# A broadcast of bias rows in two transfers, and the output bias added later

## The chip, the cores and the metric

The kernel runs on one Trainium2 chip, the same program on each of its 8 cores, and each core works on its own share of the batch. The cores exchange nothing. The time is that of the slowest core, in microseconds (us); a smaller one is better. A core has five engines with queues of their own: TensorE (PE in the profile, its weight loads PEld), VectorE (DVE), ScalarE (ACT), GpSimd (POOL) and SyncE (SP), and 16 DMA engines that serve all queues. Engines wait for each other on semaphores only, and each works through its own list in the order in which it is written.

## The reference

Two conditioned attention layers run one after the other over x of 32 sequences x 128 positions x 512 features; each adds its result to x. Cut to what matters:

```python
# layer 0 (linear attention); layer 1 differs in q, k, v only: softmax(q k^T) v
xn = layernorm(x, norm_scale, norm_bias)
q, k, v = xn @ Wq + bq, xn @ Wk + bk, xn @ Wv + bv
k = where(mask, -inf, k); v = where(mask, 0, v)
y = softmax(q, features) @ (softmax(k, positions)^T @ v)      # per head, 16 heads of 32
scale, shift = split(silu(cond) @ film_emb_W + film_emb_b)    # "the embedding": 1024 x 1024
h = layernorm(y, film_norm_scale, film_norm_bias) * (1 + scale) + shift
x = x + silu(h) @ film_out_W + film_out_b                     # film_out_b: the output bias
```

The four bias rows of this case are `bv` of layer 0, `v_b` of layer 1, and the output biases of the two layers. Each has 512 floats that are added along the feature axis, so every one of 128 partitions needs a copy.

## The kernel before

Each core has 4 sequences, worked on as two pairs. A unit `u` is one pair in one layer: units 0 and 1 are the pairs of layer 0, units 2 and 3 those of layer 1, and `s` is the sequence within a pair. Weights are split into an upper and a lower part (`w_hi` rounded by ScalarE, `w_lo` the difference, by VectorE or GpSimd), and every product is the sum of three matmuls. The order on every engine is written out by hand at the end of its block; nothing reorders it.

**The stream.** 32 pieces of 512 KB (each half a weight matrix, `w`, or one eighth of an embedding matrix, `e`) come through a ring of four buffers, `raw`. SyncE issues piece i into buffer i mod 4 once piece i-4 has been used up (`load`, L330 to L333): a weight piece when its lower part is formed, an embedding piece when TensorE has multiplied it. The order is: K, Q, V of layer 0 (pieces 0 to 5), its embedding (6 to 13), its output matrix (14, 15), then the same for layer 1 (16 to 31). TensorE takes the embedding two pieces at a time, `embed(n, k)` (L1010), placed between other work.

**The four bias rows** lie side by side in `wide` (128 x 4 x 512 floats; the tile is called wide_rows). ScalarE issues their one broadcast, 1 MB, behind the rounding of the two V pieces of layer 0 (L661), with semaphore `wide_in`. VectorE reads row 0 or 1 when it empties the V product (`v_read_out`, L1304); GpSimd reads row 2 or 3 when it adds the output bias to the residual (`bias_res`, L410), which VectorE later adds the output product to (`out_add`, L1413).

**GpSimd's list** (from L461) around the change: both lower parts of V (`lower(0, VW, .)`, L431, two subtractions each), `root` (1/sqrt of the variance, for unit 1), `k_scale` of pair 0, `bias_res(0)`, `bias_res(1)`, then a wait for the embedding's scale and shift (`film_done`), the lower parts of layer 0's output matrix, `y_root(0, .)`, the lower parts of layer 1's K matrix (`lower(1, KW, 0)` and `(1, KW, 1)`), `k_scale` of pair 1, `root(2, .)`, and after a wait for `xlo_done` the lower part `lower(1, QW, 1)`.

**VectorE beside it**: for unit 0, `z_form` (L1392, out of PSUM), `u_form` (L1401) and `u_lower` (L1410, its output is called u_lo), which read and write SBUF alone; then `k_sums` of pair 1, `out_add(0, 0)`, `x_stats(2, 0)`, `out_add(0, 1)`, `x_stats(2, 1)`. The last four give GpSimd's `root(2, .)` its input, whose result ScalarE's `x_norm(2, .)` (L529) takes, and TensorE's `turn_x(2, .)` (L766, into bank_b) waits for that: here layer 1 begins.

The functions that the change touches, and what calls them:

Of the kernel before, what the change touches and what calls it, by code (L numbers as in the profile page):

```python
# [27 lines left out]
P = 128  # L28
B, T, D, E = 32, 128, 512, 1024
# [43 lines left out]
def layer(u):  # L73
    return u // PAIRS


def pair(u):
    return u % PAIRS


def need(eng, sem, count):

    if count > 0:
        eng.wait_ge(sem, count)
# [14 lines left out]
def build():  # L99
    nc = bass.Bass("TRN2", target_bir_lowering=False)  # L100

    def dram(name, shape, dt=F32, kind="ExternalInput"):
        return nc.dram_tensor(name, shape, dt, kind=kind).ap()
# [7 lines left out]
    wide_dram = dram("wide", [4, D])  # L111
    out_dram = dram("out", [PAIRS, T, 2, D], kind="ExternalOutput")

    with ExitStack() as ctx:
        def sb(name, shape, dt=F32, c=ctx):
            return c.enter_context(nc.sbuf_tensor(name, shape, dt))

        def sem(name):
            return ctx.enter_context(nc.semaphore(name))
# [11 lines left out]
        wide = sb("wide_rows", [P, 4, D])  # L131
# [99 lines left out]
        def v_bank(u, s):  # L231
            return bank_t[:, 1] if layer(u) == 1 and s == 1 else bank_a[:, s]
# [25 lines left out]


        x_in = [sem(f"x_in{p}") for p in range(PAIRS)]  # L260
        x_second_in, zero_set = sem("x_second_in"), sem("zero_set")
        x_shift_done, y_shift_done = sem("x_shift_done"), sem("y_shift_done")
        ring_in = [sem(f"ring_in{r}") for r in range(RING)]
        (cols_in, rows_in, mask_cols_in, mask_row_in, wide_in, k_spread_in, q_spread_in, stored) = [
# [32 lines left out]
        def slot_of(i):  # L297
            return i % RING

        def loaded(eng, i):  # L300

            eng.wait_ge(ring_in[slot_of(i)], 16 * (i // RING + 1))
# [13 lines left out]
        def piece_used(eng, i):  # L316
            if PIECES[i][0] == "w":
                lower_ready(eng, i)
            else:
                _, n, k = PIECES[i]  # L320
                eng.wait_ge(emb_used, (EC * n + k) // 2 + 1)
# [62 lines left out]
        def _(pool):  # L384
            def root(u, s):

                need(pool, x_normed, 2 * (u - 1) + s + 1)
                pool.wait_ge(moments_done, 2 * u + s + 1)
                nc.gpsimd.tensor_tensor(out=rstd[:, s:s + 1], in0=moments[:, s, 1:2], in1=eps[:, 0:1], op=ALU.add).then_inc(eps_added, 1)
                pool.wait_ge(eps_added, 2 * u + s + 1)  # L390
                nc.gpsimd.tensor_tensor(out=rstd[:, s:s + 1], in0=rstd[:, s:s + 1], in1=power[:, 0:1], op=ALU.pow).then_inc(rstd_done, 1)
                if u > 0:
                    pool.wait_ge(rstd_done, 2 * u + s + 1)
                    nc.gpsimd.tensor_scalar(x_shift[:, s:s + 1], moments[:, s, 0:1], rstd[:, s:s + 1], -1.0,
                                            ALU.mult, ALU.mult).then_inc(x_shift_done, 1)

            def y_root(u, s):
                need(pool, y_normed, 2 * (u - 1) + s + 1)
                pool.wait_ge(y_moments_done, 2 * u + s + 1)
                nc.gpsimd.tensor_tensor(out=y_rstd[:, s:s + 1], in0=y_moments[:, s, 1:2], in1=eps[:, 0:1],  # L400
                                        op=ALU.add).then_inc(y_eps, 1)
                pool.wait_ge(y_eps, 2 * u + s + 1)
                nc.gpsimd.tensor_tensor(out=y_rstd[:, s:s + 1], in0=y_rstd[:, s:s + 1], in1=power[:, 0:1],
                                        op=ALU.pow).then_inc(y_rstd_done, 1)
                if u < UNITS - 1:
                    pool.wait_ge(y_rstd_done, 2 * u + s + 1)
                    nc.gpsimd.tensor_scalar(y_shift[:, s:s + 1], y_moments[:, s, 0:1], y_rstd[:, s:s + 1], -1.0,  # L407
                                            ALU.mult, ALU.mult).then_inc(y_shift_done, 1)

            def bias_res(u):  # L410

                pool.wait_ge(x_normed, 2 * u + 2)
                if u == 0:
                    pool.wait_ge(wide_in, 16)
                n = 2 + layer(u)
                for s in range(2):
                    nc.gpsimd.tensor_tensor(out=res[:, pair(u), s], in0=res[:, pair(u), s], in1=wide[:, n], op=ALU.add).then_inc(res_biased, 1)  # L417

            def k_scale(p, h):
                pool.wait_ge(k_inverted, 2 * p + h + 1)  # L420
                part = k_exp[:, 2 * h:2 * h + 2].rearrange("p c s t -> p (c s) t")
                nc.gpsimd.tensor_tensor(out=part, in0=part,
                                        in1=k_inv[:, 4 * h:4 * h + 4].unsqueeze(2).broadcast_to([P, 4, T]),
                                        op=ALU.mult).then_inc(k_scaled, 1)

            def lower(n, m, h):

                i = PLACE["w", n, m, h]
                pool.wait_ge(w_upper, UPPERS.index(i) + 1)
                for j in range(2):  # L430
                    nc.gpsimd.tensor_tensor(out=w_lo[:, m, 2 * h + j], in0=raw[:, slot_of(i), j * D:(j + 1) * D],  # L431
                                            in1=w_hi[:, m, 2 * h + j].bitcast(F32), op=ALU.subtract).then_inc(w_lower_p, 1)
# [33 lines left out]
            root(1, 1)  # L466
            k_scale(0, 0)
            k_scale(0, 1)
            bias_res(0)
            bias_res(1)  # L470
            pool.wait_ge(film_done, 1)
            lower(0, OW, 0)
            lower(0, OW, 1)
# [1 line left out]
            y_root(0, 0)  # L475
            y_root(0, 1)
            lower(1, KW, 0)
            lower(1, KW, 1)
            k_scale(1, 0)
            k_scale(1, 1)  # L480
            root(2, 0)
            root(2, 1)
            pool.wait_ge(xlo_done, 6)
            lower(1, QW, 1)
            y_root(1, 0)
            y_root(1, 1)
            bias_res(2)
            v_mask(0, 0)
            root(3, 0)
# [15 lines left out]
        def _(act):  # L505
            def upper(n, m, h):

                i = PLACE["w", n, m, h]
                loaded(act, i)
                if n == 1:  # L510

                    act.wait_ge((k_done, q_done, v_done, out_done)[m], 2 * PAIRS)
                nc.scalar.copy(w_hi[:, m, 2 * h:2 * h + 2].rearrange("p c d -> p (c d)"), raw[:, slot_of(i)]).then_inc(w_upper, 1)  # L513
# [29 lines left out]
            def k_expose(p, h):  # L543
                act.wait_ge(k_shifted, k_count(p, h))
                nc.scalar.activation(k_exp[:, 2 * h:2 * h + 2], k_exp[:, 2 * h:2 * h + 2], ACT.Exp).then_inc(k_exped, 1)
# [111 lines left out]
            for c in range(C):  # L657
                clear_wide(q_wide[:, 1, c])
            upper(0, VW, 0)
            upper(0, VW, 1)  # L660
            act.dma_start(wide[:].rearrange("p n d -> p (n d)"),  # L661
                          wide_dram.rearrange("(a n) d -> a (n d)", a=1).broadcast_to([P, 4 * D])).then_inc(wide_in, 16)
            k_expose(0, 0)
            k_expose(0, 1)
            offsets_upper()
# [10 lines left out]
            copy_embedding(0)  # L676
            upper(0, OW, 0)
            upper(0, OW, 1)
            act.wait_ge(rows_done, 3)
            act.wait_ge(mask_rows_done, 1)  # L680
            act.wait_ge(counted, 1)
# [70 lines left out]
        def _(pe):  # L752
# [268 lines left out]
            def k1(p, h):  # L1021
                if p == 0:
                    pe.wait_ge(v_read, 2 * PAIRS)
                    weights_ready(pe, 1, KW)
                else:
                    pe.wait_ge(exp_done, 8 * p + h - 3)
                for f in (2 * h, 2 * h + 1):
                    _, last = by_columns(bank_a, KW, f, True, PAIRS + p if f == 0 else None)
                last.then_inc(k_done, 1)

            def q1(p, h):
                if p == 0:
                    weights_ready(pe, 1, QW)
                else:
                    pe.wait_ge(exp_done, 8 * p + h - 1)
                for f in (2 * h, 2 * h + 1):
                    _, last = by_columns(bank_b, QW, f, True)
                last.then_inc(q_done, 1)
# [176 lines left out]
        def _(dve):  # L1215
# [88 lines left out]
            def v_read_out(u, s):  # L1304
                dve.wait_ge(v_done, 2 * u + s + 1)
                bias = wide[:, layer(u)]
                if layer(u) == 0:
                    need(dve, kv_done, 2 * (u - 1) + s + 1)
                    nc.vector.tensor_tensor(out=v0[:, s], in0=v_bank(u, s), in1=bias, op=ALU.add).then_inc(v_read, 1)
                else:  # L1310
                    dve.wait_ge(v_cleared, 1)
                    need(dve, pv_done, 8 * pair(u))
                    nc.vector.tensor_tensor(out=v1[:, s, 0:H, 0:DH], in0=v_bank(u, s).rearrange("p (h d) -> p h d", h=H),  # L1313
                                            in1=bias.rearrange("p (h d) -> p h d", h=H), op=ALU.add).then_inc(v_read, 1)
# [359 lines left out]
```

## Time and profile before

| | |
|---|---|
| time, median of 3 runs | 186.27 us (185.01 to 186.54) |
| the profiled execution's own time | 184.46 us |
| its span on the slowest core (core 5) | 182.9 us |
| spans of all cores | 179.5 us (core 4) to 182.9 us |
| granted TensorE clock | core 5: 0.989; the others: 0.998 to 1.000 |
| busy on core 5 | PE 171.1 us, DVE 121.7, ACT 85.4, POOL 61.7 |
| bias rows: the broadcast | 1024.0 KB, 8.7 us from issue to landing |
| pieces of the stream | 512.0 KB each, 5.7 us (median) from issue to landing |

The span runs from a core's first to its last instruction; the time of an execution has 1.56 us more than the slowest span here. The profiled execution was 1.81 us faster than the median of the runs. An engine is busy while an instruction runs on it; a wait stands in square brackets behind the instruction that ended it, with the releaser. The granted clock is TensorE's: 1.0 is 2.4 GHz, 0.5 is 1.2 GHz.

### The profile page before, as it was taken

What the parts mean: (1) busy time and instruction counts of PE and PEld (TensorE: products, weight loads), DVE (VectorE), ACT (ScalarE), POOL (GpSimd) and SP (SyncE); (2) the same over time, 40 slices, a digit from 0 to 9 for tenths busy, and PEclk for the clock granted to TensorE, in tenths of its full rate; (3) what the DMA queues carried; (4) which work ended last, traced back from release to release, by engine and by line L of the source; (5) the groups of instructions that cost most, each with busy time, mean ns of one, the idle gap of its engine ahead of it and who ended that gap; (6) DMA issues with size and microseconds to landing.
All of it is one profiled execution on the core that took longest, in us unless ns stands there. A gap on an engine that the chain in (4) does not pass through costs nothing.

```text
span 182.9 us, 3626 instructions; the slowest of 8 cores (179.5 to 182.9 us)
## 1 busy us (share of the span) xinstructions
PE 171.1 (94%) x1104; PEld 140.2 (77%) x1104; DVE 121.7 (67%) x281; ACT 85.4 (47%) x130; POOL 61.7 (34%) x98
## 2 busy tenths in 40 slices
PE   5889999599997999899999999999999999999893
PEld 5889757377985788789697587789999757879681
DVE  5679899555486996799597497503328896034781
ACT  4789927065667282951452042656134400535250
POOL 7600398900298634050632221037261202001100
PEclk9999999879999999999999999999999999999999
DMA  5896899578533410307786890000004370100013
GB/s 137 254 288 197 250 256 276 200 245 216 231 111 124 161 68 0 113 5 254 205 238 234 167 271 20 0 0 4 0 0 115 70 163 2 57 4 0 0 61 115
DMA packets 12477, 23.37 MB, mean 128 GB/s; under 512 B 1189, under 2 KB 7333, under 8 KB 12330
## 3 DMA queue, kind: packets, MB, share of 16 engines
q1 hardware_dynamic: 12024, 22.04, 40.6%
q10 hardware_dynamic: 434, 1.10, 2.6%
q8 instruction: 9, 0.15, 0.3%
q14 instruction: 10, 0.08, 0.2%
HBM read 18.94 MB, written 1.05 MB: 109 GB/s over the span
## 4 chain that ended last, share of the span: by engine, by line
PE 55%; DVE 11%; issue 9%; ACT 8%; DMA 8%; POOL 5%; ACTq 1%; DVEq 1%; POOLq 0%; SPq 0%
PE bank_a L827 6%; PE bank_b L827 6%; DMA raw<-stream 4%; DMA cols_sb<-cols 4%; PE bank_y L1103 4%; POOL w_lo L431 4%; PE bank_t L1010 4%; PE bank_b L1078 3%; PE bank_a L1078 3%; PE bank_t L1103 3%; PE bank_y L989 2%; PE bank_y L956 2%; ACT q_wide L637 2%; ACT w_hi L513 2%; DVE yz L1392 2%
## 5 line engine op out<-in xcount | busy, mean ns | idle before, releaser
L431 POOL TENSOR_TENSOR w_lo<-raw,w_hi 128x512 fp32r<-128x512 f32 x18 | 23.3, 1324 | 38.4 <-ACT w_hi L513 20.7
L513 ACT CAST w_hi<-raw 128x1024 fp32r<-128x1024 f32 x16 | 16.2, 1044 | 3.5 <-DMA raw<-stream 2.3
L437 POOL TENSOR_TENSOR v<-v,cols_sb 128x512 f32<-128x512 f32 x4 | 4.5, 1118 | 27.6 <-DVE v L1313 27.6
L827 PE MATMUL bank_a<-xT_hi,w_hi 128*128 128x256 f32 x48 | 12.5, 293 | 0.2 <-issue 0.2
L1392 DVE TENSOR_SCALAR yz<-bank_y,film 128x128 f32<-128x128 f32 x28 | 9.5, 405 | 4.4 <-PE bank_y L956 4.4
L827 PE MATMUL bank_a<-xT_hi,w_lo 128*128 128x256 f32 x48 | 12.0, 283 | 0.0
L621 ACT ACTIVATE prob<-bank_a,score_off 128x512 f32<-128x512 f32 x8 | 5.4, 687 | 13.6 <-PE bank_a L1082 13.6
L400 POOL TENSOR_TENSOR y_rstd<-y_moments,eps 128x1 f32<-128x1 f32 x8 | 1.6, 196 | 27.5 <-DVE y_moments L1378 27.5
L417 POOL TENSOR_TENSOR res<-res,wide_rows 128x512 f32<-128x512 f32 x8 | 10.5, 1334 | 0.0
L1010 PE MATMUL bank_t<-raw,cond_pad 128*32 128x512 f32 x64 | 8.5, 615 | 2.0 <-DMA raw<-stream 2.0
L1366 DVE RECIPROCAL y_sum<-bank_y 128x16 f32<-128x16 f32 (+1 forms) x5 | 1.2, 236 | 13.4 <-PE bank_y L1103 13.4
L827 PEld LDWEIGHTS bank_a<-xT_hi,w_hi 128*128 128x128 f32 x48 | 9.2, 191 | 1.2 <-issue 1.2
L756 PE MATMUL bank_a<-ident 128*128 128x128 f32 x56 | 8.1, 313 | 1.9 <-POOL ident L447 1.9
L756 PEld LDWEIGHTS bank_a<-ident 128*128 128x128 f32 x56 | 7.8, 227 | 1.9 <-issue 1.9
L1329 DVE SCALAR_TENSOR_TENSOR kT<-bank_a,cols_sb,kT 128x256 fp32r<-128x256 f32 x8 | 3.5, 481 | 8.6 <-ACT kT L601 8.6
L827 PEld LDWEIGHTS bank_a<-xT_hi,w_lo 128*128 128x128 f32 x48 | 9.2, 191 | 0.0
L595 ACT CAST u_hi<-yz 128x512 fp32r<-128x512 f32 (+1 forms) x10 | 5.3, 535 | 8.2 <-DVE yz L1401 8.2
L534 ACT ACTIVATE yz<-yz,y_shift,y_rstd 128x512 f32<-128x512 f32 x6 | 4.9, 815 | 8.7 <-POOL y_shift L407 8.7
L1103 PE MATMUL bank_y<-v,prob 128*128 128x99 f32 x64 | 8.7, 279 | 0.0
L621 ACT ACTIVATE prob<-bank_b,score_off 128x512 f32<-128x512 f32 x8 | 5.5, 689 | 6.8 <-PE bank_b L1082 6.8
L1260 DVE TENSOR_TENSOR w_lo<-raw,w_hi 128x1024 fp32r<-128x1024 f32 x7 | 8.5, 1253 | 0.0
L1103 PE MATMUL bank_t<-v,prob 128*128 128x99 f32 x64 | 8.2, 276 | 0.0
(240 smaller groups left out, 498.9 us busy)
## 6 DMA issues: line engine op xcount, KB each, us to landing
raw<-stream SPq DMA_DIRECT2D x32, 512.0 KB, 5.7
q_wide<-qT SPq DMA_DIRECT2D x8, 256.0 KB, 5.3
wide_rows<-wide ACTq DMA_DIRECT2D x1, 1024.0 KB, 8.7
k_wide<-kT SPq DMA_DIRECT2D x8, 128.0 KB, 2.9
out<-res SPq DMA_DIRECT2D x4, 256.0 KB, 2.0
res<-x SPq DMA_DIRECT2D x2, 256.0 KB, 3.4
res<-x SPq DMA_DIRECT2D x1, 512.0 KB, 10.3
cols_sb<-cols ACTq DMA_DIRECT2D x1, 46.0 KB, 7.4
```

The source lines that it names most:

```text
L417: nc.gpsimd.tensor_tensor(out=res[:, pair(u), s], in0=res[:, pair(u), s], in1=wide[:, n], op=ALU.add).then_inc(res_biased, 1)
L431: nc.gpsimd.tensor_tensor(out=w_lo[:, m, 2 * h + j], in0=raw[:, slot_of(i), j * D:(j + 1) * D], in1=w_hi[:, m, 2 * h + j].bitcast(F32), op ...
L513: nc.scalar.copy(w_hi[:, m, 2 * h:2 * h + 2].rearrange("p c d -> p (c d)"), raw[:, slot_of(i)]).then_inc(w_upper, 1)
L595: nc.scalar.copy(u_hi[:, s, at], z[:, s, at]).then_inc(uhi_done, 1)
L621: nc.scalar.activation(prob[:, n % 4].rearrange("p h t -> p (h t)"), chunk_bank[n % 4], ACT.Exp, bias=score_off[:, k:k + 1]).then_inc(exp_ ...
L756: nc.tensor.matmul(bank_a[:, 1, 0:P], ident[:], ident[:], start=True, stop=True)
L827: return nc.tensor.matmul(out, w[:, m, c, f * P:(f + 1) * P], x[:, c].rearrange("p s t -> p (s t)"), start=start, stop=stop)
L1010: last = nc.tensor.matmul(bank_t[tile * DH:(tile + 1) * DH, 0], cond_pad[:, k + j, :], raw[:, slot_of(pieces[j]), h * D:(h + 1) * D], star ...
L1078: nc.tensor.matmul(bank, kT[:, ks, c, s, :], q_wide[:, qs, c, s].rearrange("p h t -> p (h t)"), start=(k == 0), stop=False)
L1103: last = nc.tensor.matmul(bank[:, c // 2, k * V1:(k + WIDE) * V1], prob[:, n % 4, h, :], v1[:, s, c * HC + h:c * HC + h + WIDE, :].rearran ...
L1260: nc.vector.tensor_tensor(out=w_lo[:, m, 2 * h:2 * h + 2].rearrange("p c d -> p (c d)"), in0=raw[:, slot_of(i)], in1=w_hi[:, m, 2 * h:2 * ...
L1392: last = nc.vector.tensor_scalar(z[:, s, c], z_bank(u, s, c), film[:, layer(u), 0, c, n:n + 1], film[:, layer(u), 1, c, n:n + 1], ALU.mult ...
```

## The change

The broadcast becomes two. Row 0 (layer 0's V bias, 256 KB) is still issued where the four were; rows 1 to 3 (768 KB) are issued by ScalarE behind the rounding of layer 0's output matrix, with a semaphore of their own, `wide_rest_in`. GpSimd's two additions `bias_res(0)` and `bias_res(1)` move down its list, since their row now comes later: the first between the two lower parts of layer 1's K matrix, the second behind `root(2, .)`. VectorE's layer-1 `v_read_out` waits for the second transfer too.

```diff
@@ GpSimd, bias_res
                 if u == 0:
-                    pool.wait_ge(wide_in, 16)
+                    pool.wait_ge(wide_rest_in, 16)
@@ GpSimd, the list
             k_scale(0, 0)
             k_scale(0, 1)
-            bias_res(0)
-            bias_res(1)
             pool.wait_ge(film_done, 1)
             lower(0, OW, 0)
             lower(0, OW, 1)
...
             lower(1, KW, 0)
+            bias_res(0)
             lower(1, KW, 1)
             k_scale(1, 0)
             k_scale(1, 1)
             root(2, 0)
             root(2, 1)
+            bias_res(1)
             pool.wait_ge(xlo_done, 6)
             lower(1, QW, 1)
@@ ScalarE, the list
             upper(0, VW, 1)
-            act.dma_start(wide[:].rearrange("p n d -> p (n d)"),
-                          wide_dram.rearrange("(a n) d -> a (n d)", a=1).broadcast_to([P, 4 * D])).then_inc(wide_in, 16)
+            act.dma_start(wide[:, 0], wide_dram[0:1].broadcast_to([P, D])).then_inc(wide_in, 16)
...
             upper(0, OW, 1)
+            act.dma_start(wide[:, 1:4].rearrange("p n d -> p (n d)"),
+                          wide_dram[1:4].rearrange("(a n) d -> a (n d)", a=1).broadcast_to([P, 3 * D])).then_inc(wide_rest_in, 16)
@@ VectorE, v_read_out of layer 1
                     dve.wait_ge(v_cleared, 1)
+                    dve.wait_ge(wide_rest_in, 16)
```

On ScalarE, L513 rounds weight pieces (`upper`), here the two of V; L545 is `k_expose` of pair 0.

```order
 L637 ACTIVATE q_wide<-zero 128x1024 x4
 L513 CAST w_hi<-raw 128x1024 x2
-L661 DMA wide_rows<-wide 128x2048
+L661 DMA wide_rows<-wide 128x512
 L545 ACTIVATE k_exp<-k_exp 128x512 x2
 L632 CAST rows_hi<-rows_raw 64x512
```

The early transfer shrinks to a quarter at the same place; the other three rows follow twelve rows further down, behind the two L513 of layer 0's output matrix.

On GpSimd, behind `y_root(0, .)` (L403, L407), the four subtractions L431 are `lower(1, KW, .)`, and L417 is `bias_res(0)`.

```order
 L403 TENSOR_TENSOR y_rstd<-y_rstd,power 128x1
 L407 TENSOR_SCALAR y_shift<-y_moments,y_rstd 128x1
-L431 TENSOR_TENSOR w_lo<-raw,w_hi 128x512 x4
+L431 TENSOR_TENSOR w_lo<-raw,w_hi 128x512 x2
+L417 TENSOR_TENSOR res<-res,wide_rows 128x512 x2
+L431 TENSOR_TENSOR w_lo<-raw,w_hi 128x512 x2
 L422 TENSOR_TENSOR k_exp<-k_exp,k_inv 128x512 x2
```

The second two subtractions of K now come two additions later, while the `k_scale` (L422) that follows waits for VectorE as before.

On GpSimd, behind `root(2, .)` (L391, L394), ahead of `lower(1, QW, 1)` (L431), L417 is `bias_res(1)`.

```order
 L391 TENSOR_TENSOR rstd<-rstd,power 128x1
 L394 TENSOR_SCALAR x_shift<-moments,rstd 128x1
+L417 TENSOR_TENSOR res<-res,wide_rows 128x512 x2
 L431 TENSOR_TENSOR w_lo<-raw,w_hi 128x512 x2
 L400 TENSOR_TENSOR y_rstd<-y_moments,eps 128x1
```

Two additions stand where GpSimd waited for `xlo_done`; above, in the stretch behind `k_scale` of pair 0, four are gone.

## Rows read from the trace of the kernel before

**Rows 1.** TensorE's waits on cores 1, 4, 5: us in total, times, longest.

```profile
core 1 of [0, 1, 2, 3, 4, 5, 6, 7], span 181.3 us
PE bank_t L1010 <- DMA raw<-stream: 1.6, 3, 1.2
...
core 4 of [0, 1, 2, 3, 4, 5, 6, 7], span 179.5 us
PE bank_t L1010 <- DMA raw<-stream: 0.5, 1, 0.5
...
core 5 of [0, 1, 2, 3, 4, 5, 6, 7], span 182.9 us
PE bank_t L1010 <- DMA raw<-stream: 2.0, 1, 2.0
...
PE bank_b L766 <- ACT xt L529: 0.5, 1, 0.5
```

**Rows 2.** Chain of waits, core 5: start us, us, what.

```profile
26.50 7.59 DMA raw<-stream
```

**Rows 3.** TensorE's timeline, core 5: start us, us, instruction, [idle before <-releaser].

```profile
34.23 1.07 PE L1010 MATMUL bank_t<-raw,cond_pad 128*32 128x512 f32 x8 [2.01 <-DMA raw<-stream]
...
39.74 1.09 PE L928 MATMUL bank_a<-ident,q_exp 128*128 128x128 f32 x8
```

**Rows 4.** The same two places on core 4.

```profile
32.45 1.07 PE L1010 MATMUL bank_t<-raw,cond_pad 128*32 128x512 f32 x8 [0.51 <-DMA raw<-stream]
...
36.34 0.87 PE L928 MATMUL bank_a<-ident,q_exp 128*128 128x128 f32 x6
```

**Rows 5.** One window, core 5: busy per engine, then PEclk, DMA share, GB/s.

```profile
36.00:37.00 1.00, 1.00 (x7) 1.00 (x6) 0.00 (x0) 0.42 (x1) 0.88 (x1) 0.50 0.44 37
```

**Rows 6.** DMA by queue, 24 to 26 us (q10: ScalarE's, q1: SyncE's): packets, MB, share.

```profile
q10 hardware_dynamic: 65, 0.53, 104.7%
q1 hardware_dynamic: 2, 0.00, 0.1%
```

**Rows 7.** Landing times: the page's row of the broadcast, and L333, the stream.

```profile
wide_rows<-wide ACTq DMA_DIRECT2D x1, 1024.0 KB, 8.7
...
DMA to landing us min/median/max: 3.2/5.7/9.7
```

**Rows 8.** ScalarE, core 5: `upper(1, KW, .)`, `y_norm(0, 0)`; later `x_norm(2, 1)`.

```profile
52.36 2.00 ACT L513 CAST w_hi<-raw 128x1024 fp32r<-128x1024 f32 x2 [1.20 <-PE bank_a L839]
55.60 0.81 ACT L534 ACTIVATE yz<-yz,y_shift,y_rstd 128x512 f32<-128x512 f32 x1 [1.24 <-POOL y_shift L407]
...
73.73 0.81 ACT L529 ACTIVATE xt<-res,x_shift,rstd 128x512 f32<-128x512 f32 x1 [0.15 <-POOL x_shift L394]
```

**Rows 9.** GpSimd's timeline, core 5, 60 to 70 us.

```profile
60.48 1.75 POOL L431 TENSOR_TENSOR w_lo<-raw,w_hi 128x512 fp32r<-128x512 f32 x1
...
66.99 2.04 POOL L422 TENSOR_TENSOR k_exp<-k_exp,k_inv 128x512 f32<-128x512 f32 x2 [4.76 <-DVE k_inv L1292]
```

**Rows 10.** VectorE's timeline, core 5, 59 to 66 us.

```profile
59.97 1.10 DVE L1401 SCALAR_TENSOR_TENSOR yz<-z_tanh,yz 128x512 f32<-128x512 f32 x1
...
62.36 0.69 DVE L1410 TENSOR_TENSOR u_lo<-yz,u_hi 128x512 fp32r<-128x512 f32 x1
63.27 0.69 DVE L1401 SCALAR_TENSOR_TENSOR yz<-z_tanh,yz 128x512 f32<-128x512 f32 x1 [0.23 <-ACT z_tanh L589]
```

**Rows 11.** VectorE's waits, core 5, 56 to 76 us.

```profile
DVE v L1309 <- PE bank_a L790: 1.0, 1, 1.0
```

**Rows 12.** VectorE's timeline, core 5, 144 to 146 us.

```profile
144.56 0.68 DVE L1401 SCALAR_TENSOR_TENSOR yz<-z_tanh,yz 128x512 f32<-128x512 f32 x1
145.16 1.53 DVE L1410 TENSOR_TENSOR u_lo<-yz,u_hi 128x512 fp32r<-128x512 f32 x1
```

**Rows 13.** GpSimd in the same stretch.

```profile
144.79 1.35 POOL L437 TENSOR_TENSOR v<-v,cols_sb 128x512 f32<-128x512 f32 x1 [7.05 <-DVE v L1313]
```

**Rows 14.** GpSimd's L431, all: count, ns min/median/max, first and last start us.

```profile
L431 POOL TENSOR_TENSOR w_lo<-raw,w_hi x18: 1270/1288/1749, 21.2 to 128.0; 128x512 fp32r<-128x512 f32 x18
```

More of the change, by code:

```diff
@@ L260, in build @@
         x_in = [sem(f"x_in{p}") for p in range(PAIRS)]
-        x_second_in, zero_set = sem("x_second_in"), sem("zero_set")
+        x_second_in, zero_set, wide_rest_in = sem("x_second_in"), sem("zero_set"), sem("wide_rest_in")
         x_shift_done, y_shift_done = sem("x_shift_done"), sem("y_shift_done")
```

## The prediction, written before the run

> **What bounds the kernel now.** I began with TensorE's waits on each core, because a core's end follows TensorE's list. The first row to look at is the wait for the stream at L1010, the embedding: 2.0 us on core 5, the slowest, 1.6 on core 1 and 0.5 on core 4, the fastest [rows 1]. A second wait, 0.5 us at bank_b, is the start of layer 1 [rows 1].
>
> The chain of waits, read next, shows what the 2.0 us consist of: a piece issued at 26.50 lands 7.59 us later [rows 2], and TensorE, out of work 2.01 us before, starts at 34.23 [rows 3]. Landings of the stream take 3.2 us at best and 5.7 in the median [rows 7]. The cause is in DMA by queue: from 24 to 26 us ScalarE's queue, in which the 1 MB broadcast of the bias rows is the only transfer, moves 0.53 MB, and the stream's queue 0.00 [rows 6].
>
> The wait has a second price on core 5. From 36 to 37 us the granted clock is 0.50, that is 1.2 GHz, after TensorE stood still for 2.01 us [rows 5, 3]. From the start of that embedding step to the start of `turn_q` (L928) core 5 needs 39.74 - 34.23 = 5.51 us, core 4 needs 36.34 - 32.45 = 3.89 for the same work [rows 3, 4]: the lower clock cost 1.6 us.
>
> Last I read VectorE and GpSimd around the two places where the additions now stand [rows 9 to 14]: instructions there lengthen each other.
>
> **The early transfer.** It loses 0.75 of its 1 MB. At the 0.53 MB in 2 us of rows 6 that is 2.8 us of the DMA engines. The wait is 2.0, so the piece should be there in time. A check from the other side: issued at 26.50 as before (its issue hangs on GpSimd's lower part of V, which is not touched) and landing in the best time, 3.2, it is there at 29.7, and TensorE wants it at 34.23 - 2.01 = 32.2. Without these waits core 1 would end at 181.3 - 1.6 = 179.7, core 4 at 179.5 - 0.5 = 179.0, core 5 at 182.9 - 2.0 - 1.6 = 179.3 [rows 1], and the other five between the first two. The slowest core goes from 182.9 to 179.7: **-3.2**. Below, the bound is no gain at all (a rival). Of core 1's 1.6 us only 1.2 are its longest wait [rows 1]; the other 0.4 are waits for later pieces, whose issue follows TensorE itself and which may stay. I take half: **+0.2**, bounds 0 and 0.4.
>
> **The late transfer** moves 0.75 MB, again some 2.8 us of the DMA engines, beside the two K pieces of layer 1. ScalarE rounds those only when a product of TensorE is done (1.20 idle, released by PE), and behind them it idles another 1.24 us before `y_norm(0, 0)` [rows 8]. So the pieces may come late by about that much unnoticed. I cost it at 0. If the cover is gone, `y_norm` and TensorE's `turn_y` behind it come up to 2.8 - 1.2 = 1.6 late. `bias_res(0)` wants the rows at about 60.48 - 1.29 = 59.2, and the issue stands three clears and 1.20 us of idle time ahead of 52.36, so 8.0 us or more before that [rows 8, 9]; three quarters of the 8.7 us that the full broadcast took [rows 7] are 6.5: in time. VectorE's added wait in layer 1's `v_read_out` stands later still: 0. The extra issue on ScalarE hides in the same 1.20 us of idle time.
>
> **Four additions leave GpSimd's list behind `k_scale` of pair 0.** What follows there is a wait for the embedding, so this gains 0.
>
> **`bias_res(0)` between the two lower parts of K** is the term that costs. The additions have the size of the subtractions (128 x 512; 1.29 us in the median, rows 14) and take the time slots of `lower(1, KW, 1)`; this one now begins where GpSimd used to end, at 60.48 + 1.75 = 62.2 [rows 9], and runs for two instructions. GpSimd itself has room: it idles 4.76 us before the next `k_scale` [rows 9], and SyncE's piece that waits for this lower part is wanted much later. But VectorE starts `u_lower(0, 0)` at 62.36 and `u_form(0, 1)` at 63.27, each 0.69 us [rows 10], on tiles in SBUF alone, and until now GpSimd was silent then.
>
> What that does can be read in two ways. Either an instruction lengthens by a share: L1401 at 59.97, with GpSimd busy, took 1.10 instead of 0.69 [rows 10], 0.41 more; two of them make 0.8. Or the later one waits until the earlier one has ended: at 144.79 GpSimd's L437 begins inside VectorE's L1401, which keeps its 0.68; the L1410 that begins at 145.16 takes 1.53 and ends 0.55 behind L437's end (146.69 against 146.14) [rows 12, 13]. Here GpSimd, waiting, got its turn between two instructions of VectorE. The 1.10 fits this too: L1401 ends at 61.07, some 0.55 behind 60.5, where one GpSimd instruction gives way to the next, and that next one ends 1.16 later, at 62.23 [rows 9, 10]. I take the second reading, as the only one that explains both numbers. Then GpSimd's first subtraction runs from 62.2 to 63.5, `u_lower` ends at 64.0; the second subtraction, waiting, ends 1.16 later at 65.2; `u_form(0, 1)` ends at 65.75, where it ended at 63.27 + 0.69 = 63.96: **+1.8**. Bounds: 0 and 2.2 (were `u_lower(0, 1)` caught as well).
>
> The Trainium skill, SBUF — State Buffer, section "SBUF: two separate sides", says that VectorE, with two inputs in SBUF, and a GpSimd instruction that reads SBUF take a shared port pair as a lock, for a whole instruction, and that the other fully blocks. By that rule the sum is +1.8, by shares it would be +0.8; the trace agrees with the rule in the 1.53 us.
>
> These 1.8 us are on the path. VectorE's next wait for another engine is at `v_read_out(1, 1)` (1.0 us, L1309) [rows 11], and that stands behind `x_stats(2, 1)`; so `out_add`, `x_stats`, GpSimd's `root` and ScalarE's `x_norm(2, 1)`, released by that root [rows 8], all come 1.8 later, and TensorE, which already waits 0.5 there, waits 2.3.
>
> **`bias_res(1)`** runs where GpSimd waited for `xlo_done`, beside VectorE's lower part of Q (`lower_weight`). I cost it at 0, since VectorE's next step waits for TensorE's delayed transposes; at most one GpSimd instruction, 1.3.
>
> **Sum.** 184.46 - 3.2 + 0.2 + 1.8 = 183.3, for a profiled execution whose span was 182.9. That execution was 1.81 under the median of the runs, so I carry over the difference, -1.2: 186.27 - 1.2 = **185.1 us**. Its own range, with bounds of the small terms, is 184.4 to 186.2. Chance 0.42.
>
> **Rivals.**
> 1. *The collision is mild.* For it: L1401's 0.41, and that GpSimd's subtraction leads `u_lower` by under 0.2 us only; if VectorE comes first, one blocked instruction is left. Against it: the 1.53. With 0.8 in place of 1.8 the time is 185.1 - 1.0 = 184.1, with 0 it is 183.3. Chance 0.27.
> 2. *The lost time comes back as a low clock, and it is slower than before.* TensorE now stands 2.3 us at `turn_x(2, .)`, in two stretches with four transposes between. On core 5 one wait of 2.01 was followed by half the clock [rows 3, 5]; on core 1, whose longest was 1.2 [rows 1], none of the kind was (mean clocks: the table above). If 2.3 in two parts act as 2.0 in one, on any core near the slowest, 1.6 is added: 185.1 + 1.6 = 186.7. [...] Chance 0.20. The Trainium skill, TensorE: Matmul & The Clock Gate, section "What's actually happening", says that the low clock is the default and recent activity lifts it; by that rule two waits close together can act as one, and the fall on core 5 agrees with it.
> 3. *The split does not bring the piece earlier*, since the stream is held by its own rate. For it: waits differ from 0.5 to 2.0 between cores with the same program. Against it: the 0.00 MB of rows 6. With core 1 as it was and the collision: 181.3 + 1.8 = 183.1, +0.2, so 186.5; with core 5's clock falling as well, 184.7, so 188.1. Chance 0.11.
>
> **Range and chances.** A measurement of this kernel tells about 1% from no change, that is 184.4 and 188.1. Faster: nearly all of rival 1 and a little of the forecast, 0.33. Slower: the upper end of rivals 2 and 3, when a small term adds to them, 0.09. Same: 0.58. The range 183.3 to 187.0 leaves out some 0.05 of rival 1 below, and 0.13 of rivals 2 and 3 above.
>
> **What would show it.** In the changed kernel's profile: L1010's wait for the stream under 0.5 us on all cores and no half clock near 36 us (else step one is wrong); L1410 and L1401 at the place of 62 us about 1.7 and 1.8 us long (else rival 1); TensorE's wait at bank_b L766 near 2.3 (with a clock of 0.5 behind it: rival 2); ScalarE's `y_norm(0, 0)` still released by GpSimd, not preceded by a wait for a piece. The forecast is wrong if those two VectorE instructions keep 0.7 us, or if the embedding waits on.

## The result and the profile after

The changed kernel takes **188.15 us** (median of 4 runs, 188.03 to 190.55), the kernel before 186.41 in the same comparison (4 runs, 185.01 to 187.38): ratio 1.0147, 95% interval 1.0089 to 1.0204, so 0.9 to 2.0% slower. 185.1 was forecast, in a range up to 187.0. The profiled execution took 188.05 us with a span of 186.5, 1.55 us more than its span. The profiles kept of clear_additions and filled_wait come from slower executions (187.17 and 190.93 us), so their spans and their waits for the stream are compared with nothing below.

The spans of the profiled execution, and the head of its page (`PEclk` gives tenths of the full clock in 40 slices; the last two rows are DMA issues with KB and us to landing):

```profile
core 0: 186.2 us, clock 0.988
core 1: 186.0 us, clock 0.991
core 2: 186.5 us, clock 0.991
...
core 4: 185.3 us, clock 1.000
core 5: 182.5 us, clock 0.999
core 6: 185.1 us, clock 0.997
```
```profile
PE 171.3 (92%) x1104; PEld 141.1 (76%) x1104; DVE 122.7 (66%) x281; ACT 85.3 (46%) x130; POOL 62.6 (34%) x98
...
PEclk9999999999999999979999999999999999999999
...
wide_rows<-wide ACTq DMA_DIRECT2D x1, 768.0 KB, 7.1
...
wide_rows<-wide ACTq DMA_DIRECT2D x1, 256.0 KB, 3.8
```

TensorE's work is what it was (171.3 us), apart from one dip of the clock, the 7. The two transfers land in 3.8 and 7.1 us, the one before in 8.7 [rows 7]. What grew is TensorE's waits, here on core 2, the slowest (total us, times, longest; lines stand one or two further down than before):

```profile
PE bank_t L1011 <- DMA raw<-stream: 3.1, 2, 2.3
PE bank_b L767 <- ACT xt L529: 2.0, 1, 2.0
...
PE bank_a L849 <- ACT w_hi L513: 1.3, 1, 1.3
...
PE bank_b L990 <- DVE q_exp L1301: 0.9, 1, 0.9
```

Against [rows 1] three things stand out. The waits for the stream did not close: there are none on core 5, the fastest, but 3.1 us on core 2, which had 2.3 before. The wait at bank_b, where layer 1 begins, went from 0.5 to 2.0 us on all eight cores. And a wait of 0.9 at L990, ahead of `out_rows(0, 1)`, is new, again on all eight.

**The collision.** VectorE of core 5 around the place of [rows 10], then GpSimd (start, duration, engine and line):

```profile
58.72 1.68 DVE L1412 TENSOR_TENSOR u_lo<-yz,u_hi 128x512 fp32r<-128x512 f32 x1
60.31 1.77 DVE L1403 SCALAR_TENSOR_TENSOR yz<-z_tanh,yz 128x512 f32<-128x512 f32 x1
62.01 0.68 DVE L1298 TENSOR_REDUCE q_max<-bank_b 128x16 f32<-128x512 f32 x1
62.79 0.69 DVE L1301 TENSOR_TENSOR q_exp<-bank_b,q_max 128x512 f32<-128x512 f32 x1
```
```profile
55.60 2.99 POOL L417 TENSOR_TENSOR res<-res,wide_rows 128x512 f32<-128x512 f32 x2
58.55 2.99 POOL L431 TENSOR_TENSOR w_lo<-raw,w_hi 128x512 fp32r<-128x512 f32 x2
```

`u_lower(0, 0)` and `u_form(0, 1)` take 1.68 and 1.77 us where they took 0.69 each. From the start of the first to the end of the second it is 62.08 - 58.72 = 3.36, before 63.96 - 62.36 = 1.60 [rows 10]: +1.8, as forecast. Behind them stand `q_max` and `q_exp`, which read PSUM and keep 0.7 us.

**What followed from it.** VectorE now comes late to layer 1, and no longer waits long ahead of `lower_weight`. Core 5: VectorE, GpSimd, ScalarE, TensorE:

```profile
70.56 0.69 DVE L1310 TENSOR_TENSOR v<-bank_a,wide_rows 128x512 f32<-128x512 f32 x1 [0.38 <-PE bank_a L791]
71.17 1.22 DVE L1261 TENSOR_TENSOR w_lo<-raw,w_hi 128x1024 fp32r<-128x1024 f32 x1
```
```profile
70.66 0.55 POOL L391 TENSOR_TENSOR rstd<-rstd,power 128x1 f32<-128x1 f32 x1
71.38 1.13 POOL L394 TENSOR_SCALAR x_shift<-moments,rstd 128x1 f32<-128x1 f32 x1 [0.17 <-POOL rstd L391]
```
```profile
72.72 0.81 ACT L529 ACTIVATE xt<-res,x_shift,rstd 128x512 f32<-128x512 f32 x1 [1.02 <-POOL x_shift L394]
```
```profile
63.74 0.47 PE L990 MATMUL bank_b<-w_hi,u_hi 128*128 128x512 f32 x1 [0.92 <-DVE q_exp L1301]
73.67 0.63 PE L767 MATMUL bank_b<-ident,xt 128*128 128x128 f32 x4 [1.98 <-ACT xt L529]
```

`lower_weight` begins at 71.17 and ends at 72.39. GpSimd's `x_shift`, one number for each partition, begins inside it and ends at 72.51: 1.13 us instead of 0.27. ScalarE's `x_norm(2, 1)` had been waiting 0.15 us for it [rows 8], and now waits 1.02. The Trainium skill, SBUF — State Buffer, section "SBUF: two separate sides", says that of a VectorE instruction with two inputs in SBUF and a GpSimd instruction that reads SBUF the first to start keeps the shared ports until it has ended, and that the other is fully blocked. This row agrees: an operation on 128 numbers waits for one on 128 x 1024, and ends 0.12 us behind it.

**The clock.** Behind that wait TensorE's granted clock fell on cores 0, 1, 2, 3 and 7. Core 0 stands still for most of 74 to 76 us and then runs at 0.50 (1.2 GHz) from 76 to past 79 us (busy time of PE, PEld, DVE, ACT, POOL, then the clock, DMA share, GB/s):

```profile
74.00:76.00 2.00, 0.16 (x2) 0.19 (x3) 0.55 (x1) 1.12 (x2) 2.00 (x3) 1.00 0.21 33
76.00:77.00 1.00, 1.00 (x6) 0.90 (x6) 0.09 (x1) 1.00 (x3) 1.00 (x1) 0.50 0.92 344
...
79.00:80.00 1.00, 1.00 (x9) 1.00 (x9) 1.00 (x3) 1.00 (x2) 0.00 (x0) 0.80 0.00 0
```

What the fall cost can be read between two places of TensorE's list: the second half of `turn_x(2, .)` and layer 1's first embedding step, which waited for no piece on any core. First core 6, without the fall, then core 2, with it:

```profile
75.88 0.63 PE L767 MATMUL bank_b<-ident,xt 128*128 128x128 f32 x4 [1.96 <-ACT xt L529]
...
82.48 1.14 PE L949 MATMUL bank_y<-attn,q_expT 128*128 128x132 f32 x8 [0.28 <-DVE attn L1324]
...
90.19 1.06 PE L1011 MATMUL bank_t<-raw,cond_pad 128*32 128x512 f32 x8
```
```profile
77.43 0.63 PE L767 MATMUL bank_b<-ident,xt 128*128 128x128 f32 x4 [1.98 <-ACT xt L529]
...
92.14 2.06 PE L1011 MATMUL bank_t<-raw,cond_pad 128*32 128x512 f32 x16
```

Core 6 needs 14.31 us, and so do cores 4 and 5, and before the change all eight to within 0.01. Core 2 needs 14.71, the other four with the fall 14.43 to 14.64: it cost 0.1 to 0.4 us. On the way core 2 was up to 1.25 us behind core 6, but it got most of that back, in part where core 6 waited for another engine, as at L949.

So the slowest core adds up to: 179.5 us (the median before of span minus waits for the stream, core 5 with its low clock left out), 0.9 + 1.5 for the two waits, 3.1 for the stream, 0.4 for the clock, and 0.6 for its first weights (L849 above), which begin at 13.08 us, on core 2 before at 12.51, ahead of everything that the change touches: 186.0, measured 186.5. Where the last half microsecond lies is not shown.

### The profile page after: what moved, and what is told of

It is laid out like the page before. It is cut to its first block, busy times and chain, and to the rows that moved or that the text cites. A ratio compares the mean times of both kernels' runs of the same rounds, so it can differ in the third digit from the quotient of the medians.

```text
span 186.5 us, 3631 instructions; the slowest of 8 cores (182.5 to 186.5 us)
## 1 busy us (share of the span) xinstructions
PE 171.3 (92%) x1104; PEld 141.1 (76%) x1104; DVE 122.7 (66%) x281; ACT 85.3 (46%) x130; POOL 62.6 (34%) x98
## 4 chain that ended last, share of the span: by engine, by line
PE 64%; DVE 11%; DMA 9%; issue 6%; POOL 3%; ACT 3%; ACTq 1%; DVEq 1%; POOLq 0%; SPq 0%
PE bank_a L828 8%; PE bank_b L828 6%; DMA raw<-stream 4%; DMA cols_sb<-cols 4%; PE bank_y L1104 4%; PE bank_t L1011 4%; PE bank_b L1079 3%; PE bank_a L1079 3%; PE bank_t L1104 3%; DVE yz L1403 2%; PE bank_y L990 2%; PE bank_y L957 2%; PE bank_a L786 2%; PE bank_y L936 2%; POOL w_lo L431 2%
## 5 line engine op out<-in xcount | busy, mean ns | idle before, releaser
L431 POOL TENSOR_TENSOR w_lo<-raw,w_hi 128x512 fp32r<-128x512 f32 x18 | 23.4, 1327 | 41.5 <-ACT w_hi L513 21.4
L513 ACT CAST w_hi<-raw 128x1024 fp32r<-128x1024 f32 x16 | 16.1, 1044 | 3.1 <-PE bank_a L840 2.8
L757 PE MATMUL bank_a<-ident 128*128 128x128 f32 x56 | 9.0, 336 | 1.9 <-POOL ident L447 1.9
L417 POOL TENSOR_TENSOR res<-res,wide_rows 128x512 f32<-128x512 f32 x8 | 10.5, 1338 | 0.0
L757 PEld LDWEIGHTS bank_a<-ident 128*128 128x128 f32 x56 | 8.7, 249 | 1.9 <-issue 1.9
```

The source lines that it names most:

```text
L757: nc.tensor.matmul(bank_a[:, 1, 0:P], ident[:], ident[:], start=True, stop=True)
```

## The experiments

The first four runs separate the places of the additions from the transfers. Theory 1 of their expectations holds the additions responsible; the others the transfers, the stream or the clock. The kernel before ran beside each group, and each ratio is to it.

**late_additions**: one broadcast as before, the additions where the change puts them.

```diff
+            lower(1, KW, 0); bias_res(0); lower(1, KW, 1)
+            root(2, 1); bias_res(1)
```


> The kernel before with its one 1 MB broadcast, and the two additions of the output bias at the changed kernel's places in GpSimd's list. Theory 1 (the additions' places cost the time): VectorE's u_lower(0, 0) and u_form(0, 1) take about 1.7 us each instead of 0.69, TensorE waits about 0.9 us before out_rows(0, 1) and about 2.0 us (0.5 before) at bank_b ahead of layer 1, every core ends about 2.4 us or more later, with half clock behind the wait on several cores; time 188 to 190, as in the changed kernel. Theory 2 (the transfers cost it: the late one crowds the stream): nothing of this, time within 1% of 186.4.

Ratio 1.0115 (1.0036 to 1.0195). VectorE's two instructions on core 0:

```profile
60.77 1.68 DVE L1410 TENSOR_TENSOR u_lo<-yz,u_hi 128x512 fp32r<-128x512 f32 x1
62.37 1.77 DVE L1401 SCALAR_TENSOR_TENSOR yz<-z_tanh,yz 128x512 f32<-128x512 f32 x1
```

The same 1.68 and 1.77, the same two TensorE waits of 0.9 and 2.0. The loss comes with the additions alone.

**small_transfer**: only row 0 transferred, early; the other rows zeroed by GpSimd; additions in their old place.

```diff
-            act.dma_start(wide[:], all four rows)
+            act.dma_start(wide[:, 0], row 0)
+            nc.gpsimd.memset(wide[:, 1:4], 0.0)   # behind root(0, 1)
```


> The kernel before with the early broadcast cut to the 256 KB of layer 0's V bias; the other three rows are set to zero by GpSimd in an idle stretch and are not loaded (the biases they hold are left out), and the additions stand in their old places. It shows the smaller early transfer alone. If the prediction's first step holds (the piece comes earlier, the embedding's waits close): TensorE's wait for the stream under 0.5 us on all cores, slowest span about 179.7, time about 183. If the stream is held by its own rate (theory 3): waits of 0 to 2.5 us remain on some cores, time 185 to 186.5, within 1% of before.

Ratio 0.9997 (0.9952 to 1.0042): no gain, and TensorE's waits for the stream remain, from none on core 6 to 3.9 us on core 0. As a test of the time its evidence is weak, since the zeroing has a price of its own. It runs beside VectorE's `x_norm` at the start, which takes 0.55 us before; GpSimd and VectorE of core 1:

```profile
7.98 1.38 POOL L463 MEMSET wide_rows<- 128x1536 f32 x1
```
```profile
8.14 1.50 DVE L1233 TENSOR_SCALAR xt<-res,moments,rstd 128x512 f32<-128x512 f32 x1 [0.52 <-POOL rstd L391]
```

The first weights begin at 12.9 to 13.5 us on the eight cores, before at 12.2 to 12.7, and the span minus the waits for the stream is 180.8 in the median of the cores, 179.5 before.

**clear_additions**: split as in the change, the additions where VectorE leaves GpSimd alone.

```diff
             lower(1, KW, 0)
-            bias_res(0)
             lower(1, KW, 1)
+            bias_res(0)    # s = 0 behind u_form(0, 1), s = 1 behind u_lower(0, 1)
...
-            bias_res(1)
             lower(1, QW, 1)
+            pool.wait_ge(w_lower_v, 7)
+            bias_res(1)
```


> The changed kernel, both transfers as they are, with the additions kept away from VectorE's two-input instructions in SBUF: bias_res(0) behind both lower parts of K, its first half once u_form(0, 1) is done, its second once u_lower(0, 1) is done, and bias_res(1) behind lower(1, QW, 1), once VectorE has done the lower parts of V. Theory 1: u_lower(0, 0) and u_form(0, 1) are back at 0.69 us, the wait before out_rows(0, 1) is gone and the one at bank_b back at 0.5, no half clock behind it; time 184.5 to 186.5. Theory 2: the transfers are unchanged, so the time stays at 188.

Ratio 0.9986 (0.9941 to 1.0031): VectorE's two instructions are back at 0.68 and 0.69 us, the loss is gone, the late transfer with it costs nothing that can be measured, and the hoped-for gain is not there either.

**filled_wait**: the changed kernel, with 14 products of the identity between the two halves of `turn_x(2, .)`, where TensorE waits.

```diff
             turn_x(2, 0)
+            fill(14)
             turn_x(2, 1)
```


> The changed kernel with 14 small products of the identity (results unused) on TensorE between turn_x(2, 0) and turn_x(2, 1), where it stood still for 2.0 us. They remove nothing of the wait. If the fall to half clock behind that wait comes from TensorE's standing still: clock 1.00 on all cores from 70 to 85 us, slowest spans shorter by the 1.6 us that the fall was reckoned at, time about 186.5. If the fall has another cause, or costs nothing: time as in the changed kernel, 188.

Ratio 1.0136 (1.0092 to 1.0181). TensorE on core 3:

```profile
71.03 0.60 PE L772 MATMUL bank_b<-ident,xt 128*128 128x128 f32 x4
71.47 3.29 PE L762 MATMUL bank_a<-ident 128*128 128x128 f32 x28
74.59 0.60 PE L772 MATMUL bank_b<-ident,xt 128*128 128x128 f32 x4
```

The clock stayed at 1.00 there on all eight cores, but the filling took 3.29 us where the wait was 2.0, which is more than the 0.1 to 0.4 us that the fall costs. The run shows that the fall can be avoided, and not that anything is gained by it.

Two questions were left: which additions, and why the embedding waits on. Theory C: the delay by `bias_res(0)` is also what sets `lower_weight` against `x_shift`. Theory D: each group of additions has its own price. Theory A: the ring holds the embedding's pieces back. Theory B: what is left of the broadcast does.

**first_only** and **second_only**: the changed kernel with the other group of additions put where clear_additions has it.

```diff
 first_only, from the changed kernel        second_only, from the changed kernel
-            bias_res(1)  # root(2, 1)      -            bias_res(0)  # between K's parts
+            bias_res(1)  # lower(1, QW, 1) +            bias_res(0)  # behind both, with waits
```


> As the changed kernel, but bias_res(1) stands where clear_additions has it; bias_res(0) stays between the lower parts of K. Theory C (one chain: the delay of VectorE by bias_res(0) is also what sets lower_weight against GpSimd's x_shift(2,1)): both TensorE waits stay, 0.9 us before out_rows(0,1) and 2.0 at bank_b before layer 1, x_shift(2,1) takes 1.1 us, the span without waits for the embedding is some 182.5, time near 188. Theory D (each group of additions has its own price): the 0.9 stays, the wait at bank_b falls to 0.5 to 1.1, x_shift(2,1) takes 0.27, time near 187.

> As the changed kernel, but bias_res(0) stands where clear_additions has it; bias_res(1) stays behind root(2,1). Theory C: no wait before out_rows(0,1), 0.5 us at bank_b, x_shift(2,1) 0.27 us, span without waits for the embedding some 179.7, time near 185.7. Theory D: the wait at bank_b is 1.4 to 2.0 us, x_shift(2,1) takes 1.1 us, time near 187.

first_only: ratio 1.0115 (1.0019 to 1.0210), second_only: 1.0016 (0.9974 to 1.0057). Core 7 of the first, core 1 of the second:

```profile
PE bank_b L768 <- ACT xt L530: 2.0, 1, 2.0
...
PE bank_b L991 <- DVE q_exp L1302: 0.9, 1, 0.9
```
```profile
PE bank_b L769 <- ACT xt L531: 0.5, 1, 0.5
```
```profile
L394 POOL TENSOR_SCALAR x_shift<-moments,rstd x2: 265/265/265, 67.1 to 69.0; 128x1 f32<-128x1 f32 x2
```

Theory C holds: `bias_res(0)` causes both waits, `bias_res(1)` nothing that can be measured.

**shift_first**: the changed kernel, with VectorE's `lower_weight` made to wait for `x_shift(2, 1)`.

```diff
+            dve.wait_ge(x_shift_done, 4)
             lower_weight(QW, 0, 1)
```


> The changed kernel with one wait more on VectorE: lower_weight of layer 1's Q starts only when GpSimd's x_shift(2,1) is done. If lower_weight is what blocks x_shift(2,1) (1.1 us instead of 0.27): x_shift takes 0.27, TensorE's wait at bank_b before layer 1 falls from 2.0 to some 1.1, the wait of 0.9 before out_rows(0,1) stays, the span without waits for the embedding falls by 0.9 (to about 181.7), no half clock behind it; time some 1 us below the changed kernel, ratio 1.005 to 1.011. If the delay of VectorE by bias_res(0) alone sets that wait: it stays at 2.0.

Ratio 1.0051 (1.0007 to 1.0096), about a third of the changed kernel's loss. Core 3: TensorE's wait, GpSimd, VectorE:

```profile
PE bank_b L767 <- ACT xt L529: 1.1, 1, 1.1
```
```profile
71.29 0.27 POOL L394 TENSOR_SCALAR x_shift<-moments,rstd 128x1 f32<-128x1 f32 x1 [0.17 <-POOL rstd L391]
71.51 3.47 POOL L417 TENSOR_TENSOR res<-res,wide_rows 128x512 f32<-128x512 f32 x2
```
```profile
71.73 2.13 DVE L1261 TENSOR_TENSOR w_lo<-raw,w_hi 128x1024 fp32r<-128x1024 f32 x1 [0.56 <-POOL x_shift L394]
```

The small operation is back at 0.27, the wait at 1.1, and no core's clock fell in this stretch. `lower_weight` now collides with `bias_res(1)` instead (2.13 us, 3.47 for two additions), where nobody waits.

**no_early_transfer**: clear_additions without any early transfer (its expectation says what is left out).

```diff
-            act.dma_start(wide[:, 0], row 0)
+            nc.gpsimd.memset(wide[:, 0], 0.0)     # at the start
```


> Leaves out layer 0's V bias: its row is zeroed by GpSimd at the start, and nothing of the broadcast is transferred early; the late transfer and the additions are as in clear_additions. Theory A (the ring holds the embedding back: pieces 9 to 11 are issued together near 27 us, when GpSimd has finished the lower part of V): the pieces land as in clear_additions, 9 at 31 to 33.5 us, TensorE's waits for the embedding stay at a mean of some 2 us over the 8 cores (2.1 in clear_additions) and the time near 185.6 (within 1 us). Theory B (what is left of the broadcast still holds them back): the waits fall below 0.5 us on every core, time 182 to 183.

Ratio 1.0021 (0.9980 to 1.0062): taking the whole broadcast out of the embedding's way gains nothing in time. Neither theory is right alone, since the waits did get shorter (table below): piece 9, the first of three issued together, lands 3.2 to 5.3 us after its issue on the eight cores, in the changed kernel 4.5 to 7.2. Where the time went that these waits gave back is not shown.

**early_issue**: clear_additions with V's lower part ready earlier.

```diff
-            for c in range(C): clear_wide(q_wide[:, 1, c])   # ScalarE, moved to later idle time
             upper(0, VW, 0)
...
-            lower(0, VW, 1)                                  # GpSimd
+            lower_weight(VW, 1)                              # VectorE, ahead of k_shift_first(1)
```


> clear_additions with the lower part of V ready earlier: ScalarE's four clears of q_wide move from ahead of V's rounding to later idle time, and the lower part of V's second piece is formed by VectorE (1.2 us) instead of GpSimd (2.6 us). Theory A: piece 8 of the stream is issued some 1.2 us earlier (near 22.7), pieces 9 to 11 some 2 to 2.5 us earlier (near 24.5); piece 9 lands by 31 us on all cores, the waits for the embedding fall to a mean below 0.7 us, time 182 to 184. Theory B: pieces land as before, since the queues only share the same rate with the early transfer: waits near 2 us, time 185.6. Either way the changed order on ScalarE and VectorE may cost up to 1 us.

Ratio 0.9960 (0.9929 to 0.9992). The waits at 32 to 38 us are gone on all cores. Those near 40 us stay; core 6:

```profile
40.16 1.07 PE L1015 MATMUL bank_t<-raw,cond_pad 128*32 128x512 f32 x8 [0.90 <-DMA raw<-stream]
```

**late_last_step**: clear_additions with TensorE's last embedding step of layer 0 behind the first half of `k0(1, 0)`.

```diff
-            embed(0, 6)
-            k0(1, 0)
+            k0(1, 0, lambda: embed(0, 6))                    # between its two halves
```


> clear_additions, but TensorE's last embedding step of layer 0 (pieces 12 and 13) stands behind the first half of k0(1,0), some 1.6 us later. If the wait near 40 us belongs to the ring (pieces 12 and 13 are issued when the second step has used their buffers, near 33.5, and land 5 to 7 us later): the waits at 40 to 42 us (0.7 to 2.8 on six of eight cores in clear_additions) shrink by up to 1.6 each, those at 32 to 36 stay; mean of the waits falls from 2.1 to about 1, time 184.5 to 185, ratio 0.990 to 0.998. If the pieces simply come later too, since their rate is the limit: the waits stay near 2.1 and the time at 185.6.

Ratio 0.9931 (0.9891 to 0.9971), in the range that its expectation gives for the ring. Against clear_additions, from which it differs in this step alone, that is 0.5% less time, but the two intervals overlap.

**early_and_late**: both; and **one_broadcast_early**: the kernel before with the same edits.

```diff
+            early_issue and late_last_step together; two clears ahead of copy_embedding(0)
```


> early_issue and late_last_step in one; two of the clears of q_wide stand ahead of copy_embedding(0) instead of behind the late transfer. If both waits for the embedding come from the ring: none over 0.5 us on nearly all cores, turn_y's wait back at 1.1 (1.45 in early_issue), spans 179.3 to 180.5, ratio 0.985 to 0.993. If the pieces' rate is the limit, as early_issue, 0.996.

> The kernel before (one broadcast of 1 MB, additions in their old place) with the edits of early_and_late. If the broadcast costs the embedding nothing but what the ring's lateness leaves open: as early_and_late within 0.3 per cent. If the full megabyte ahead of pieces 8 to 11 holds them back by its 2.8 us: waits of 1 to 2.5 us at 32 to 36 us on most cores, ratio 0.995 to 1.005, so 0.5 to 1.5 per cent slower than early_and_late.

early_and_late: 0.9929 (0.9877 to 0.9980), some 0.7% faster than the kernel before and, by the two ratios, 2% than the changed one. Like late_last_step and, by less, early_issue, it is faster than both; but it is no faster than late_last_step alone, though the waits at both places are gone. one_broadcast_early: 1.0041 (1.0000 to 1.0083), with waits of 0.4 to 1.3 us at 32 to 38 us on seven cores, where 1 to 2.5 was expected. The two intervals do not touch: with both edits the kernel with one megabyte early takes about 1.1% longer than the one with a quarter. Of these 2 us the profiles put 0.7 on the waits at 32 to 38 us and 0.5 on those in layer 1; the rest is not assigned, and the places of the additions differ too.

TensorE's waits for the stream by place, in us: the sum over the rows like that of L1015 above, of 0.15 us or more, divided by 8 cores, one profiled execution each. first_only and one_broadcast_early have one more each, of 1.5 and 1.3 us on one core, at 104 to 107 us.

| | 32 to 38 us (steps 2, 3) | 38 to 44 (last step) | layer 1, 86 to 99 |
|---|---|---|---|
| before (1 MB early) | 0.64 | 0.62 | 0.12 |
| late_additions (1 MB) | 1.15 | 0.61 | 0.63 |
| changed kernel (256 KB) | 0.61 | 1.07 | 0.47 |
| small_transfer (256 KB) | 0.51 | 0.78 | 0.21 |
| first_only (256 KB) | 0.15 | 0.98 | 0.11 |
| second_only (256 KB) | 0.05 | 1.07 | 0.14 |
| shift_first (256 KB) | 0.33 | 0.57 | 0.13 |
| no_early_transfer (none) | 0.12 | 0.59 | 0.25 |
| early_issue (256 KB) | 0.00 | 0.60 | 0.09 |
| late_last_step (256 KB) | 0.58 | 0.29 | 0.27 |
| early_and_late (256 KB) | 0.00 | 0.03 | 0.66 |
| one_broadcast_early (1 MB) | 0.68 | 0.04 | 1.13 |

The five kernels with 256 KB and the ring as it was (the changed kernel to shift_first) have 0.33 in the mean in the first column, the two with 1 MB 0.90. In the second column they have 0.89 against 0.62: about half of what the smaller transfer saves at the second and third steps is lost again at the last. Single executions scatter widely (0.05 to 0.61 in one column), so this share is rough.

## Why the prediction was wrong, step by step

The sum was 183.3 for a profiled execution, measured 188.05. Of the 4.8 us between them 2.9 are the stream's waits (3.1 on the slowest core, 0.2 forecast), 0.6 the chain behind the collision (2.4 for 1.8), 0.4 the clock and 0.6 the start; the remainder is not assigned.

**The early transfer (-3.2): this step failed.** Three things were wrong in it.

First, the check "issued at 26.50, landing in 3.2". Pieces 9, 10 and 11 go out together, behind a piece 8 that is still on its way: on core 0 that one is issued at 24.0 and lands 4.9 us later. Core 5 of the changed kernel, pieces 9 to 11, issued from 26.5 to 27.4, and SyncE's waits from 17 to 28 us, before and after:

```profile
L333 SPq DMA_DIRECT2D raw<-stream x3: 327/381/383, 26.5 to 27.4; - x3
...
DMA to landing us min/median/max: 4.9/5.7/7.1
```
```profile
SPq L309 <- POOL w_lo L431: 7.4, 2, 5.1
```
```profile
SPq L309 <- POOL w_lo L431: 7.6, 2, 5.4
```

On core 5 the step came true: piece 9 lands 4.9 us after its issue, before 7.6, and the wait of 2.0 is gone. On cores 0 and 1 it takes 6.8 and 7.2, before 5.9 and 5.2, and TensorE waits 1.2 and 1.6 us for it. In the mean of the eight cores its landing went from 6.0 to 5.6, not to 3.2.

SyncE sits 7.4 of 11 us before a full ring, waiting for GpSimd's lower part of V, and 7.6 in the changed kernel, so nothing is issued sooner. The shorter broadcast leaves part of the DMA engines' time unused instead: from 24 to 28 us their busy share on core 5 is 0.70 in the mean, before 1.03 (the profile's figure, which can pass 1). I had read the 0.00 MB of [rows 6] as a queue kept out by another. It was so for piece 8, issued at 23.8; pieces 9 to 11 had not been issued.

Second, I took core 5 and its neighbours in [rows 1] for all cores. The rows I had not read are those of the last step before, here on cores 0 and 2; core 1's 1.2 us, which I took for the early wait, stands there too, at 40.48 us:

```profile
40.66 1.07 PE L1010 MATMUL bank_t<-raw,cond_pad 128*32 128x512 f32 x8 [1.39 <-DMA raw<-stream]
```
```profile
40.59 1.06 PE L1010 MATMUL bank_t<-raw,cond_pad 128*32 128x512 f32 x8 [1.53 <-DMA raw<-stream]
```

Pieces 12 and 13 go out when the second step has freed their buffers, at 33.66 and 34.08 on core 0, and land 4.5 and 6.4 us later. The broadcast is long over. The "0.2" that I kept for later pieces was 1.2 to 1.5 us on four of the cores (0, 1 and 2 at the last step, 3 at the third). Third, with those left, the slowest core before was worth about 181.8 and not 179.7, even had the first step been right. late_last_step, which moves one step of TensorE and no transfer, bears this out: 0.29 us a core are left there, and the time is 0.7% below that of the kernel before.

Rival 3 (the stream is held by its own rate) named the right outcome. Its reason holds in part at most: the moment of issue and the pieces already on their way hold the stream, since early_issue closes the waits at 32 to 38 us. Why one piece lands in 4.5 us on one core and in 7.2 on another with the same program, no run shows.

**The late transfer (0): right.** ScalarE still waits for TensorE ahead of K, and for GpSimd ahead of `y_norm(0, 0)`, as in [rows 8]:

```profile
48.73 2.12 ACT L513 CAST w_hi<-raw 128x1024 fp32r<-128x1024 f32 x2 [1.85 <-PE bank_a L840]
51.96 0.81 ACT L534 ACTIVATE yz<-yz,y_shift,y_rstd 128x512 f32<-128x512 f32 x1 [1.11 <-POOL y_shift L407]
```

**`bias_res(0)` (+1.8): the lock was right, its price too small.** VectorE lost exactly the 1.8. TensorE lost 2.4: 0.9 ahead of `out_rows(0, 1)`, where I had followed only `out_add`, `x_stats` and `root` and not `q_shift(1, 1)`, which stands behind `u_form(0, 1)` in VectorE's list; and 1.5 at bank_b. Of that 1.5, 0.6 is the rest of the collision (shift_first: 0.5 to 1.1) and 0.9 the second collision, of `lower_weight` with `x_shift`. I had costed VectorE being late and had not asked what it would now run beside. That the wait at bank_b is 2.0 us, near the 2.3 forecast, is luck: 0.9 of the lateness was taken ahead of `out_rows(0, 1)`, and the second collision put 0.9 back.

**`bias_res(1)` (0): right** (second_only). I bounded its own collision with `lower_weight` by 1.3. In the changed kernel it begins at 72.48 us on core 5, just behind the end of `lower_weight` (72.39); in shift_first the two do collide, where nobody waits.

**The clock (rival 2, 1.6 us): the mechanism came, its size was wrong.** A wait of 2.0 us brought the fall on five cores of eight here, on three in late_additions and on seven in first_only; one of 1.1 on none (shift_first). It cost 0.1 to 0.4 us and not 1.6. The 1.6 came from [rows 3, 4], a stretch in which TensorE of core 4 waits for no other engine; here, at full clock, it does (the 0.28 us at L949), so part of the slow time would have been idle anyway.

## What to carry to other kernels

Before costing a shorter transfer, look at what the next transfer's issue waits for: a ring that is full behind a slow engine can leave the DMA engines without work in the time that a smaller transfer frees. List the waits by place and on all cores; a step that helps one place can shift the wait to the next one on the same ring. When an engine is made late, ask not only who waits for it but what it now runs beside: the second collision, on an operand of 128 numbers, cost TensorE 0.9 us, the first one 1.5.

## What the runs showed of the hardware

- VectorE and GpSimd, each with several instructions on SBUF in a row, take turns: 1.68 and 1.77 instead of 0.69 us on VectorE, 2.99 for two on GpSimd where two alone take 2 x 1.27 [rows 14]. VectorE's instructions that read PSUM (1.36 for four of `z_form`) were not lengthened. An operation of 128 x 1 that takes 0.27 alone took 1.13.
- Transfers of 512 KB issued within 1 us of each other land one behind the other: 4.9, 5.7 and 7.1 us on one core, 5.4, 7.7 and 8.4 on another, where the shortest landing of a piece before is 3.2 [rows 7].
- A fall of TensorE's clock to 0.50 cost 1.6 us near 36 us on core 5 before [rows 3, 4], and 0.1 to 0.4 near 76 in the changed kernel.
